# Last slot of every eighth chunk fetched row by row by the sync engine, in a two-layer graph convolution

## The diff under test

In chunks 8, 16, ..., 48 of each layer (`lone_chunks`) the last slot is no longer gathered by GpSimd. The sync engine fetches its 128 rows one by one, 16 in each of the eight chunks before: for each row it reads the source node from `idx_all` into a register and issues a DMA of that one row, in eight pieces, into `single_rows`, a buffer of its own. The first rows of such a group wait until the slot before it in that buffer has been summed. VectorE and TensorE wait on `s_single` for this slot. A row of the first table has 520 columns in place of 514; the factor still takes two.

```diff
-    RW = D + 2
+    RW = D + 8
+    FW = 2
+    PIECES = 8
...
+    EVERY = 8
+    SP_ROWS, AC_ROWS = 16, 0
+    assert (SP_ROWS + AC_ROWS) * EVERY >= P
...
+        single_rows = sb("single_rows", [P, RW])
...
-        factors = sb("factors", [TR, NT, RW - D])
+        factors = sb("factors", [TR, NT, FW])
...
+        lone_chunks = range(EVERY, NC - 2, EVERY)
+
+        def lone(i, c):
+
+            return i in lone_chunks and c == slots_of(i) - 1
+
         def landed(L, i, c):
 
             n = L * NC + i
-            return 16 * sum(c < slots_of(m % NC) for m in range(n % SETS, n + 1, SETS))
+            return 16 * sum(c < slots_of(m % NC) and not lone(m % NC, c) for m in range(n % SETS, n + 1, SETS))
+
+        def singles_in(i):
+
+            return 16 * P * (i // EVERY)
+
+        def single_parts(i):
+
+            share = SP_ROWS + AC_ROWS
+            at = i % EVERY * share
+            return range(at, min(at + SP_ROWS, P)), range(min(at + SP_ROWS, P), min(at + share, P))
+
+        def load_single(engine, L, i, p):
+
+            into = i // EVERY * EVERY + EVERY
+            slot = first_slot(into) + slots_of(into) - 1
+            node = engine.value_load(idx_all[p:p + 1, slot:slot + 1])
+            width = D if L else RW
+            engine.dma_start(single_rows[p:p + 1, 0:width], table[L][bass.ds(node, 1), 0:width],
+                             max_dma_last_dim=4 * width // PIECES).then_inc(s_single[L], 16)
...
         def rows_of(n, c):
-            return rows[n % SETS][:, c, :]
+            return single_rows[:, :] if lone(n % NC, c) else rows[n % SETS][:, c, :]
...
@@ sync engine, in the loop over chunks, between load_own and the wait for s_ready @@
+                    if i < lone_chunks[-1]:
+                        if L and i == 0:
+                            sp.wait_ge(s_tx, lone_chunks[-1] + 1)
+                        elif i == 0:
+                            sp.wait_ge(s_factor_out, 48)
+                        elif i % EVERY == 0:
+                            sp.wait_ge(s_tx, L * NC + i + 1)
+                        for p in single_parts(i)[0]:
+                            load_single(sp, L, i, p)
                     sp.wait_ge(s_ready, i + 3)
                     store_chunk(array, i, s)
...
@@ GpSimd @@
                     for c in range(slots_of(i)):
+                        if lone(i, c):
+                            continue
...
@@ VectorE, one_hot in the first layer @@
-                    dve.wait_ge(s_gath[n % SETS][c], landed(L, i, c))
+                    if lone(i, c):
+                        dve.wait_ge(s_single[L], singles_in(i))
+                    else:
+                        dve.wait_ge(s_gath[n % SETS][c], landed(L, i, c))
...
@@ TensorE, slot_ready @@
-                if L:
+                if L and lone(i, c):
+                    pe.wait_ge(s_single[L], singles_in(i))
+                elif L:
                     pe.wait_ge(s_gath[(NC + i) % SETS][c], landed(L, i, c))
```

More of the change, by code:

```diff
@@ L259, in gnn_kernel @@
         s_gath = [[sem(f"slot_rows_in{u}_{c}") for c in range(SLOTS)] for u in range(SETS)]
+        s_single = [sem(f"single_rows_in{L}") for L in range(2)]
         s_pass, s_dpass, s_apass = sem("pool_passed"), sem("vector_passed"), sem("scalar_passed")
@@ L382, in _ @@
                 for n0, n1 in ((ACT_ROWS, TA), (TA, TR)):
-                    sp.dma_start(table_rows[n0:n1, :, D:RW], factors[n0:n1, :, :]).then_inc(s_factor_out, 16)
+                    sp.dma_start(table_rows[n0:n1, :, D:D + FW], factors[n0:n1, :, :]).then_inc(s_factor_out, 16)
             sp.wait_ge(s_scales, 1)
@@ L648, in _ @@
             with nc.allow_non_contiguous_dma(reason="the factor in each row of the table"):
-                act.dma_start(table[0].rearrange("(p t) n -> p t n", t=NT)[0:ACT_ROWS, :, D:RW],
+                act.dma_start(table[0].rearrange("(p t) n -> p t n", t=NT)[0:ACT_ROWS, :, D:D + FW],
                               factors[0:ACT_ROWS, :, :]).then_inc(s_factor_out, 16)
```

## The program it belongs to

```python
def prop(h):
    return jax.ops.segment_sum(h[src] * norm[:, None], dst, num_segments=x.shape[0])
def cheb_conv(x, W0, W1, b):
    return x @ W0 + prop(x) @ W1 + b

h = relu(layernorm(x))                       # 6250 x 512
h = cheb_conv(h, W1_0, W1_1, b1)
h = layer_norm(h, gamma, beta)
h = where(h >= 0, h, 0.01 * h)
out = x + cheb_conv(h, W2_0, W2_1, b2)
```

## Where the time went without the edit

| | |
|---|---|
| median of 3 runs | 2078.7 us (2076.95 to 2078.99) |
| profiled execution | 2078.18 us, span 2076.4 us |
| PE busy | 1739.2 us (84%) |
| GpSimd busy | 1506.1 us (73%) |
| VectorE busy | 772.8 us (37%) |
| ScalarE busy | 317.4 us (15%) |
| 1536 gathers on GpSimd | 1453.7 us busy, 471.3 us idle before them, 468.7 of it issue |
| GpSimd's DMA queue | 422.78 MB, 69.2% of 16 engines' span |

### One profiled run, no edit

The page is one execution under the profiler, slowest core; times in us unless marked ns, Lnnn a source line. Parts: engine busy times, 40 slices in busy tenths (PEclk is TensorE's granted clock), DMA queues, the critical chain, the costliest instruction groups (busy, mean ns, idle before and its releaser), DMA issues.

```text
span 2076.4 us, 25930 instructions
## 1 busy us (share of the span) xinstructions
PE 1739.2 (84%) x8740; PEld 669.3 (32%) x8740; DVE 772.8 (37%) x2411; ACT 317.4 (15%) x647; POOL 1506.1 (73%) x1596
## 2 busy tenths in 40 slices
PE   3449888888888888888888888888888898888888
PEld 3423333333333332223233333333332333333333
DVE  9844444444444444444442222212222122222121
ACT  7801111111111111111111111001110011110010
POOL 2277777777777777777777777777777777777775
PEclk9759999999999999999999999999999999999999
DMA  9898888888888888888878888888888888888885
GB/s 255 273 311 256 242 245 240 244 245 243 234 241 242 241 242 236 235 243 242 241 228 265 247 256 256 252 246 256 254 256 251 255 250 252 256 257 250 249 248 182
DMA packets 188713, 514.94 MB, mean 248 GB/s; under 512 B 45270, under 2 KB 46957, under 8 KB 187338
## 3 DMA queue, kind: packets, MB, share of 16 engines
q0 software_dynamic: 128576, 422.78, 69.2%
q1 hardware_dynamic: 56374, 90.16, 12.6%
q10 hardware_dynamic: 3638, 0.42, 0.3%
HBM read 472.40 MB, written 40.84 MB: 247 GB/s over the span
## 4 chain that ended last, share of the span: by engine, by line
POOL 69%; issue 23%; DVE 4%; PE 3%; DMA 1%; ACT 0%; SPq 0%; POOLq 0%; ACTq 0%; DVEq 0%
POOL arena L560 68%; DVE w_all L844 1%; PE ps L1356 1%; PE ps L1232 1%; DVE work L844 1%; POOL arena L513 1%; DMA table<-arena 0%; DMA arena<-table,idx_all 0%; DVE stats L853 0%; DVE arena L862 0%; DMA src_i<-in_src_dram 0%; PE ps L1224 0%; ACT arena L689 0%; ACT arena L679 0%; PE ps L1364 0%
## 5 line engine op out<-in xcount | busy, mean ns | idle before, releaser
L560 POOL DMA_INDIRECT arena<-table,idx_all x1536 | 1453.7, 946 | 471.3 <-issue 468.7
L1356 PE MATMUL ps<-arena,hots 128*32 128x512 f32 x5048 | 725.7, 610 | 140.1 <-DVE hots L1023 75.2
L1356 PEld LDWEIGHTS ps<-arena,hots 128*32 128x32 f32 x5048 | 187.3, 110 | 650.6 <-issue 453.0
L1023 DVE TENSOR_SCALAR hots<-iota_f,loc_all,arena 128x64 f32<-128x64 f32 (+1 forms) x768 | 232.0, 333 | 322.1 <-DMA arena<-table,idx_all 320.9
L1232 PE MATMUL ps<-arena 128*128 128x512 f32 (+1 forms) x432 | 196.6, 597 | 35.8 <-ACT arena L689 35.8
L1232 PE MATMUL ps<-w_all,arena 128*128 128x512 f32 (+1 forms) x432 | 196.2, 597 | 35.8 <-ACT arena L689 35.8
L679 ACT ACTIVATE arena<-ps,scal 128x512 f32<-128x512 f32 x106 | 72.9, 688 | 923.3 <-PE ps L1420 885.8
L1232 PE MATMUL ps<-arena,work 128*128 128x512 f32 (+1 forms) x432 | 197.1, 599 | 0.0
L1232 PE MATMUL ps<-w_all,work 128*128 128x512 f32 (+1 forms) x432 | 193.4, 591 | 0.0
L1140 DVE SCALAR_TENSOR_TENSOR ps<-ps,scal,arena 128x512 f32<-128x512 f32 x52 | 39.4, 758 | 349.2 <-PE ps L1232 349.2
L1224 PE MATMUL ps<-ident,arena 128*128 128x128 f32 x848 | 138.8, 288 | 30.3 <-DMA scal<-node_scales 23.6
(11 more groups left out here) (158 smaller groups left out, 729.2 us busy)
## 6 DMA issues: line engine op xcount, KB each, us to landing
arena<-table SPq DMA_DIRECT2D x106, 256.0 KB, 3.9
arena<-table,idx_all POOLq DMA_INDIRECT x1550, 3.9
table<-arena SPq DMA_DIRECT2D x53, 256.0 KB
arena<-in_x_dram SPq DMA_DIRECT2D x53, 256.0 KB, 5.9
out_dram<-arena SPq DMA_DIRECT2D x53, 256.0 KB
table<-arena SPq DMA_DIRECT2D x10, 1124.4 KB
arena<-in_x_dram POOLq DMA_DIRECT2D x9, 1120.0 KB, 34.7
w_all<-in_L_gnn_W_dram SPq DMA_DIRECT2D x2, 1024.0 KB, 13.4
```

Of the source, the lines that this page charges most:

```text
L560: nc.gpsimd.indirect_dma_start(out=rows_of(n, c)[0:rn, 0:RW if L == 0 else D], out_offset=None, in_=table[L][0:NEAR if near else N, :], in ...
L1023: hot = nc.vector.tensor_scalar(hot_of(n, c)[:, cols], iota_f[:, cols], loc, factor_of(i, c), ALU.is_equal, ALU.mult)
L1356: return nc.tensor.matmul(tx_ps[n % 2][strip, :], hot_of(n, c)[:, strip], rows_of(n, c)[:, 0:D], start=start, stop=stop)
```

## On the chip

The edit cost 6.4% of the run time.

The changed kernel takes 2211.03 us (median of 8 runs, 2206.8 to 2214.22) against 2078.42 us of the kernel before on the same chips: 132.6 us more, ratio 1.0637 (95% interval 1.0624 to 1.0649).

The account below looks back on a forecast made before the run. GpSimd's gathers, one each 1.25 us, were taken to set the pace in both layers: 2078.7 - 15 = 2063.7 us, with 0 to 3 us charged for pieces and columns. Predicted 2065 us, range 2060 to 2115.

Parts of the forecast that it names:

- Twelve gathers of 1.25 us less, 15 us, all on the path: Chunk loops of both layers: GpSimd drops 12 of 1536 gathers, 12 x 1.25 = 15 us, giving 2063.7 us.
- A row costs about 0.8 to 0.9 us, just under the limit: Sync engine: each index read and one-row transfer was taken to cost about 0.8 to 0.9 us, 16 in each chunk.
- The limit: Sync engine: beside its present issues it has room for about 16 x 0.95 us in a chunk.
- Rows land late by a few us at most and TensorE recovers: Chunks needing single rows: a few us late at most; TensorE recovers, as GpSimd works up to three buffers ahead.
- The way to the other side: Sync engine: at 1.12 us pitch a chunk costs 21.1 us, 2.4 over GpSimd's, about 2270 us; slower had chance 0.36.
- The 36% given to a slower kernel: Whole kernel: chance 0.36 of being slower by over 0.2%, against 0.58 for faster and 0.06 for within 0.2%.
- 0 to 3 us for the pieces and the extra columns: DMA engines at 82%: pieces of about 256 bytes and six extra columns were charged 0 to 3 us.

## Afterwards

### Why the prediction was wrong

The main cause: the sync engine spends 0.97 us on each single row, 0.51 of it to read the node's index from the buffer into a register and 0.26 on the issue itself, the rest on small steps between. Sixteen rows and its other duties are 18.8 us in a chunk of the first layer and 19.6 in the second, where GpSimd's gathers need 18.3. So the sync engine sets the pace, and its lateness adds a round trip at every changed slot. With the index read once a chunk instead of 16 times and as many transfers as before, the kernel took 2063.8 us instead of 2211.03.

- **Twelve gathers of 1.25 us less, 15 us, all on the path: right.** With these gathers left out and nothing put in their place the kernel took 2062.82 us against 2078.84, a ratio of 0.9923 (0.9907 to 0.994).
- **A row costs about 0.8 to 0.9 us, just under the limit: this step failed.** The profile of the kernel before gave only bounds, 0.52 us between two issues on one register and 1.12 between two issues of which the later one reads its register anew. I placed the price between them on the ground that the row's read has no bounds check. It was 0.97 us in most rows and up to 1.02 us on average over a run of 16. The rows of the reads, before, after, and with one read a chunk (ns: lowest, median, highest), show what I missed:

```profile
L394 SPq TENSOR_LOAD <-base_i x263: 262/269/699, 126.2 to 2057.7; - x132
L394 SPq FUSED_REGOPS  x263: 152/152/159, 126.5 to 2058.0; - x132
...
L332 SPq TENSOR_LOAD <-idx_all x1536: 262/507/715, 153.2 to 2127.9; - x192
...
L508 SPq TENSOR_LOAD <-idx_all x96: 263/372/472, 155.3 to 1962.4; - x96
```

The register arithmetic beside each old read (0.15 us) is indeed gone, but the read itself, 0.27 us in the kernel before, takes 0.51 in the run of single rows. The same buffer read once a chunk takes 0.37, so the buffer alone does not explain it; why a read behind a single-row transfer is longer stays open. The limit, the room that the sync engine has in a chunk for each row, I had put at 0.95 us. That was about right for the first layer (18.76 - 16 x 0.97 leaves 3.2 us of other duties, and 18.3 - 3.2 is 16 x 0.94); in the second, with some 4 us of other duties, it was about 0.9. So, by this sum, a tenth of a microsecond a row decided the sign of the result. With half as many reads and issues for the same bytes the kernel took 2064.98 us.
- **Rows land late by a few us at most and TensorE recovers: wrong as well.** TensorE waited 16.35 us and VectorE up to 17.9 us at such slots, as the last 16 rows were issued one chunk before they were due by an engine already behind. When the chunk's sums came late, the sync engine waited for them in turn before it issued the next rows. With two buffers and every group begun one chunk earlier the time fell from 2211.03 to 2169.14 us, so about a third of the loss goes with this.
- **The way to the other side was right in kind.** It said that the sync engine would need 2.4 us more than GpSimd in a chunk and named 2270 us, from a pitch of 1.12. At 0.97 the excess is 0.5 us in the first layer and 1.3 in the second, plus the round trip in every eighth chunk, which it did not have. The 36% given to a slower kernel was too little for a margin that the profile left open.
- **0 to 3 us for the pieces and the extra columns: right.** The wider rows alone took 2078.27 us against 2078.84, and rows sent in one piece instead of eight 2210.23 against 2211.03.
- **The loss by terms,** from the two traces: 99.0 us in which GpSimd waits for sums, 27.0 more at the turn between the layers, where it waits for the first layer's stores, 21.5 more after the last gather, and 15.0 back for the gathers left out: 132.5 us, against 132.1 between the two spans. The terms overlap by some 3 us, as a wait for sums takes in the 0.3 us of issue that every gather has. At the end three chunks are still to be stored when the last gather starts, where it was one.

The Trainium skill, page "DMA: Bandwidth & Descriptors", section "Latency and other measured facts", gives `tensor_load` a floor of about 600 ns. These reads are TENSOR_LOAD in the traces, and they took 262 ns at the least and 507 in median in the changed kernel, 269 in median in the kernel before; the measurement decides.

### What to carry to other kernels

Work moved to an idle engine has a price for each instruction in the time of that engine's own queue, and an engine that looks idle may have no room for 16 reads and 16 issues in every period. Before moving work, add up the whole round of the receiving engine against the period of the engine that is relieved. Take the price of an instruction from a place where it stands behind the same neighbours: here the same kind of read took 0.27 us in one place and 0.51 in another. When the bounds of a price lie on both sides of the limit, as 0.52 and 1.12 us did around 0.95, the profile leaves the sign open. A transfer in pieces that is due at a fixed chunk needs slack before its last piece, above all when its issuer waits for the consumer; one chunk more of it, with a second buffer, gave back 42 us here.

### What the runs showed of the hardware

The wait for the last single rows also slowed TensorE just after it. The changed kernel around one such slot of the first layer (start, us, then operation, and the idle time before it):

```profile
747.93 2.78 PE L1404 MATMUL ps<-arena,hots 128*32 128x512 f32 x24 [1.13 <-DVE hots L1069]
767.06 1.06 PE L1404 MATMUL ps<-single_rows,hots 128*32 128x512 f32 x1 [16.35 <-DVE hots L1069]
```

and the windows there (window, length, busy by engine, granted clock, DMA share, GB/s):

```profile
740.00:748.00 8.00, 6.19 (x29) 2.24 (x31) 2.80 (x7) 0.79 (x2) 6.17 (x7) 1.00 0.75 220
748.00:756.00 8.00, 2.71 (x24) 0.60 (x24) 1.42 (x4) 0.69 (x1) 5.88 (x7) 0.89 0.86 277
756.00:764.00 8.00, 0.00 (x0) 0.00 (x0) 0.00 (x0) 0.00 (x0) 4.73 (x5) 0.50 0.77 221
...
767.00:772.00 5.00, 4.94 (x18) 1.84 (x19) 3.02 (x13) 1.04 (x2) 0.94 (x1) 0.57 0.13 52
772.00:776.00 4.00, 3.48 (x12) 1.52 (x10) 0.00 (x0) 0.71 (x2) 2.85 (x4) 1.00 0.77 217
```

The granted clock fell from 1.00 to 0.50, from 2.4 to 1.2 GHz, while TensorE was idle, and the strip products on the single rows took 1061 ns each (median of 48) in place of 592 in the kernel that read one index a chunk and in the one with two buffers. It was back at 1.00 from 772 us on. TensorE's part of the round trip, 767.06 to 771.64 us, is thus about 2 us longer than at the full clock, some 24 us over twelve slots: an estimate from 1061 against 592 ns, and no run parts it from the rest of the 42 us that two buffers gave back. The Trainium skill, page "TensorE: Matmul & The Clock Gate", section "Part 1: The HAM clock gate", tells of a gate that halves the clock by how busy the engine has been; this trace agrees, with 0.50 while TensorE was idle and 1.00 soon after it had resumed.

Behind a single-row transfer, a read of one index into a register cost the sync engine twice what the issue of the transfer cost (0.51 against 0.26 us). The sync engine's reads in the kernel before took 0.27 us. With the register kept, the issues followed each other every 0.35 us, faster than I expected from the 0.52 us between two large transfers on one register.
